# Attention 2: half the filler masks, the first half's sums and values ahead of the second half's maxima on PE; attention 3: exp table ahead of the value copy

## Chip, cores and metric

One Trainium2 chip, 8 cores, one image a core; no core waits for another. The metric is the device time in microseconds (us) of the slowest core. PE is TensorE, DVE is VectorE, ACT is ScalarE, POOL is GpSimd, SP is SyncE.

## What is computed

Each image is 64 channels of 16 x 16 pixels (256 tokens of 64 numbers). Six residual steps follow one another, so the whole kernel is one long chain:

```
x = x + conv(groupnorm(x))                     # masked rank-8 1x1 convolution
x = x + attention1(groupnorm(x))               # one head, not causal
t = tokens(x)
t = t + attention2(layernorm(t))               # 8 query heads, 4 key heads of 8, rotary, causal
t = t + mixture2(layernorm(t))                 # 8 experts, the top 2, gelu(x W1 + b1) W2 + b2
t = t + attention3(layernorm(t))               # one head of 64, causal
t = t + mixture3(layernorm(t))                 # layernorm again inside, 8 experts, the top 2
```

In attention 2 the part that matters here is, for the query tokens of one half:

```
scores = q @ k.T / sqrt(8); scores += causal mask
p      = exp(scores - max over keys)
out    = (p @ v) / sum(p);  t = t + out @ Wo.T
```

## The kernel before

The 256 tokens are two halves of 128 (half 0 and half 1). Every engine has one program written out by hand, and semaphores tie them together; each engine issues in that order, so what stands in a program is the order of the work.

**Attention 2 on PE.** Scores are made twice. First with the queries on the partitions, so that DVE can take the largest score of each query (`largest`, L1182 to L1188; half 0 reads 4 PSUM banks, half 1 reads 8 half banks). DVE writes the maxima as extra rows into `b_QK`; PE turns them (`with_maxima`, L842), ACT (half 0, L1046) or DVE (half 1, L1194) copies the result to `b_QM`, and PE makes the scores again with the keys on the partitions and the maxima already taken off (L852 for half 0, L883 for half 1). ACT takes the exponentials in three pieces of 128 x 1024 (`b_P`, L1051): piece 0 is half 0 with its own keys, pieces 1 and 2 are half 1 with the keys of half 0 and of half 1. `weighted` (L859) multiplies a piece with ones (`sums`: the denominators) or with V (`values`). DVE takes the reciprocal of the sums (`b_R`, L1198), multiplies (`b_on`, L1203), and `projected` (L872) applies Wo. Then come the residual, a layer norm on DVE and POOL, and its transpose on PE (L334), which opens mixture 2.

**Fillers.** Where PE would wait, the program puts work whose result nobody uses: `keep_warm` multiplies zeros with 512 columns (L252), and around the maxima PE writes causal masks several times into banks whose real mask is written once anyway (`causal_mask`, L789, 256 columns). The table `WARM` (L598) holds how many; `first_maxima` counts rounds of three masks after the maxima of half 0, `second_maxima` those after half 1.

**Half 1 of attention 3 on ACT.** After the four gelus of mixture 3's half 0 (L477) ACT copies the values out of PSUM (`third_value`, L1065), loads the exp table by way of a one-column activation on `warm` (L1074), takes the exponentials (`single_exp`, L372), loads the gelu table back (L1076), and copies the gates of mixture 3's half 0 (`mix_gates_out`, L547). Its next work is the gelus of half 1.

Of the kernel before, what the change touches and what calls it, by code (L numbers as in the profile page):

```python
# [19 lines left out]
F16 = mybir.dt.float16  # L20
U32 = mybir.dt.uint32
ALU = mybir.AluOpType
ACT = mybir.ActivationFunctionType
# [3 lines left out]
C, HW = 64, 256  # L27
DUP, HALF = 2, 2
PX = HW // HALF
RANK = 8  # L30
NJ = RANK // 2
NH, NKV, HD = 8, 4, 8
PAR = NH // NKV
# [60 lines left out]
def build(nc, a, out):  # L94
    with ExitStack() as ctx:
        def sb(name, shape, dt=F32):
            return ctx.enter_context(nc.sbuf_tensor(name, shape, dt))
# [3 lines left out]
        def bank(i):  # L101
            return PS[:, i, :]
# [13 lines left out]
        def part(pack, name):  # L116
            return packs[pack][:, columns(pack, name)]
# [6 lines left out]
        identh = sb("identh", [128, 128], F16)  # L124
        mask_mn = sb("mask_mn", [128, 128], BF16)
        mask_nm = sb("mask_nm", [128, 128], BF16)
# [3 lines left out]
        warm = sb("warm", [128, 8])  # L130
# [44 lines left out]
        QT, QM, KT = sb("b_QT", [128, HALF, PAR, PX], F16), sb("b_QM", [128, HALF, PAR, PX], F16), sb("b_KT", [128, HALF, PX], F16)  # L175
# [29 lines left out]
        ld, s, n, b = Signals(), Signals(), Signals(), Signals()  # L205
# [140 lines left out]
        def half_rows(h):  # L346
            return slice(C * h, C * h + C)

        def scores_of(at, causal, keys):
            return bank(at)[:, HW:HW + keys] if causal else bank(at)[:, 0:keys]  # L350
# [18 lines left out]
        def single_exp(act, w, g, h, at, causal):  # L369
            keys = PX * (h + 1) if causal else HW  # L370
            act.wait_ge(g.nmx, h + 1)
            act.activation(w.P[:, h, 0:keys], scores_of(at, causal, keys), ACT.Exp, bias=w.nmx[:, h:h + 1],  # L372
                           accum_out=w.den[:, h:h + 1]).then_inc(g.p, 1)
# [99 lines left out]
        def mix_gelu(act, l, h, p):  # L473
            k = (EP + 1) * h + p
            act.wait_ge(m[l].h, EP * h + p + 1)
            at = HID_BANK[k % 2]
            act.activation(mix[l].hid[:, h, p, :, :, :].rearrange("p r c x -> p r (c x)"), PS[:, at:at + 2, 0:CH * PX], ACT.Gelu)\  # L477
                .then_inc(m[l].hid, 1)
# [65 lines left out]
        def mix_gates_out(act, l, h):  # L544
            k = (EP + 1) * h + EP
            act.wait_ge(m[l].g_ps, h + 1)
            act.activation(mix[l].gb[:, h, :, :].rearrange("p a x -> p (a x)"), bank(HID_BANK[k % 2]), ACT.Copy).then_inc(m[l].gb, 1)  # L547
# [42 lines left out]
        def rows(g):  # L590
            return slice(ROW * g, ROW * g + ROW)

        def par_px(x):
            return x.rearrange("p (r x) -> p r x", r=PAR)
# [1 line left out]
        A1_SCORES = (4, 7)  # L596

        WARM = {"start": 10, "image": 4, "second_image": 5, "second_norm": 6, "first_rows": 3, "first_probabilities": 3, "first_turned": 1,  # L598
                "second_input": 2, "second_rows": 2, "first_maxima": 4, "second_maxima": 1, "first_sums": 3, "mixture_input": 1,
                "mixture_rows": 1, "projection": 1, "third_query": 1, "third_probabilities": 1, "third_values": 2, "third_products": 2,  # L600
                "third_scores": 2, "third_turned": 1}
        FILLS = 15
# [97 lines left out]
        def _(pe):  # L700
# [6 lines left out]
            for j in range(NJ):  # L707
                pe.wait_ge(s.xm, j + 1)
                for h in range(HALF):
                    last = pe.matmul(bank(4)[half_rows(h), 0:PX], conv_w[:, j, :], xm[:, j, PX * h:PX * h + PX],  # L710
                                     start=(j == 0), stop=(j == NJ - 1), skip_group_check=True)
# [12 lines left out]
            for h in range(HALF):  # L724
                last = pe.matmul(bank(0)[half_rows(h), 0:PX], part("attn1", "wq1")[half_rows(h), :], xn1[half_rows(h), :], start=True, stop=True)
# [6 lines left out]
            for h in range(HALF):  # L732
                last = pe.matmul(bank(5 + h)[:, 0:C], xn1[half_rows(h), :], wvo[half_rows(h), :], start=True, stop=True)
# [8 lines left out]
            for l, name in enumerate(("wg2", "wg3")):  # L742
                last = pe.matmul(bank(0)[0:C, HW + E * l:HW + E * l + E], center[:, :], part("prep", name)[0:RAW, :], start=True, stop=True,
                                 skip_group_check=True)
# [5 lines left out]
            for h in range(HALF):  # L750
                last = pe.matmul(bank(5 + h)[:, 0:C], X1c[half_rows(h), :], ident[half_rows(h), half_rows(h)], start=True, stop=True)
# [26 lines left out]
            for h in range(HALF):  # L778
                pe.matmul(bank(2 + h)[:, 0:QK * HD], x[half_rows(h), PX * h:PX * h + PX], part("attn1", "wqkv")[half_rows(h), 0:QK * HD],
                          start=True, stop=True).then_inc(b.qkv_ps, 1)  # L780
            for h in range(HALF):
                last = pe.matmul(bank(6 + h)[:, 0:NKV * HD], x[half_rows(h), PX * h:PX * h + PX], part("attn1", "wqkv")[half_rows(h), QK * HD:],
                                 start=True, stop=True)
# [4 lines left out]
            def causal_mask(to, mask):  # L788
                pe.matmul(to, ident16[:, :], mask[:, :].unsqueeze(1).to_broadcast([128, PAR, 128]), start=True, stop=False,  # L789
                          skip_group_check=True)  # L790
# [18 lines left out]
            heads = QK16[:, :, :, :].rearrange("p h (k g) d -> p h k (g d)", g=NKV)  # L809
            pe.wait_ge(b.lo, 2)  # L810
            pe.wait_ge(b.copies, 2)
            for h in range(HALF):
                for r in range(PAR):
                    last = pe.transpose(bank(2).bitcast(F16)[:, HW * h + PX * r:HW * h + PX * r + PX], heads[:, h, r, :], identh[:, :])
# [5 lines left out]
            for g in range(NKV):  # L820
                for r in range(PAR):
                    last = pe.matmul(bank(4 + g)[:, PX * r:PX * r + PX], QT[rows(g), 0, r, :], KT[rows(g), 0, :],  # L822
                                     start=False, stop=True, skip_group_check=True)
# [3 lines left out]
            for pair in ((2, 3), (0, 1)):  # L827
# [4 lines left out]
                for g in pair:  # L832
                    for r in range(PAR):
                        last = pe.matmul(bank(g)[:, HW * r:HW * r + HW], QT[rows(g), 1, r, :], KT[rows(g), :, :].rearrange("p h x -> p (h x)"),
                                         start=False, stop=True, skip_group_check=True)
            last.then_inc(b.s, 1)


            def with_maxima(h, at):
                pe.wait_ge(b.mx, h + 1)  # L840
                for r in range(PAR):
                    last = pe.transpose(bank(at).bitcast(F16)[:, PX * r:PX * r + PX], heads[:, h, r, :], identh[:, :])  # L842
                last.then_inc(b.qM_ps, 1)

            with_maxima(0, 4)
            for _ in range(WARM["first_maxima"]):
                for g in range(1, NKV):
                    causal_mask(par_px(bank(4 + g)[:, 0:HW]), mask_nm)
            pe.wait_ge(b.qM[0], 1)
            causal_mask(par_px(bank(4)[:, 0:HW]), mask_nm)  # L850
            for g in range(NKV):
                last = pe.matmul(par_px(bank(4 + g)[:, 0:HW]), KT[rows(g), 0, :], QM[rows(g), 0, :, :],  # L852
                                 start=False, stop=True, skip_group_check=True)
            last.then_inc(b.st, 1)
            def weighted(to, lhs, u, start, stop):

                for r in range(PAR):
                    for g in range(NKV):
                        last = pe.matmul(to[rows(g), 0:PX], lhs(r, g), P2[:, u, g, r, :], start=(start and r == 0),  # L859
                                         stop=(stop and r == PAR - 1), skip_group_check=True)  # L860
                return last

            def values(k):
                return lambda r, g: V2[:, k, r, g, :]
# [4 lines left out]
            def projected(h):  # L869

                pe.wait_ge(b.on, h + 1)
                pe.matmul(bank(PROJ_BANK[h])[:, 0:C], on2[:, h, :], part("attn2", "wo2"), start=True, stop=True).then_inc(b.y, 1)  # L872


            with_maxima(1, 0)
            for _ in range(WARM["second_maxima"]):
                for g in range(1, NKV):
                    causal_mask(par_px(bank(g)[:, HW:]), mask_nm)
            pe.wait_ge(b.qM[1], 1)
            causal_mask(par_px(bank(0)[:, HW:]), mask_nm)  # L880
            for k in range(HALF):
                for g in range(NKV):
                    last = pe.matmul(par_px(bank(g)[:, HW * k:HW * k + HW]), KT[rows(g), k, :], QM[rows(g), 1, :, :],  # L883
                                     start=False, stop=True, skip_group_check=True)
            last.then_inc(b.st, 1)


            pe.wait_ge(b.ex, 1)
            weighted(bank(6), sums, 0, True, True).then_inc(b.den, 1)
            weighted(bank(5), values(0), 0, True, True).then_inc(b.o, 1)  # L890
            keep_warm(pe, 4, WARM["first_sums"])
            projected(0)
            pe.wait_ge(b.ex, 2)
# [101 lines left out]
        def _(act):  # L995
# [67 lines left out]
            def third_value(h):  # L1063
                act.wait_ge(g3.v_ps, h + 1)
                act.activation(a3.v[:, h, :], bank(X3_BANK[h])[:, PX:PX + C], ACT.Copy).then_inc(g3.v, 1)  # L1065
# [4 lines left out]
            act.activation(warm[:, 4:5], warm[:, 0:1], ACT.Gelu)  # L1070
            for p in range(EP):
                mix_gelu(act, 1, 0, p)
            third_value(1)
            act.activation(warm[:, 5:6], warm[:, 0:1], ACT.Exp)  # L1074
            single_exp(act, a3, g3, 1, S3_BANK[1], True)
            act.activation(warm[:, 6:7], warm[:, 0:1], ACT.Gelu)  # L1076
            mix_gates_out(act, 1, 0)
            for p in range(EP):
                mix_gelu(act, 1, 1, p)
            mix_gates_out(act, 1, 1)  # L1080
# [343 lines left out]
```

## Time and profile before

| | us |
|---|---|
| median of 3 runs | 79.28 (79.24 to 79.46) |
| the profiled execution, its own time | 79.75 |
| its span on the slowest core (core 2) | 77.8 |
| spans of the eight cores | 76.1 to 77.8 |
| PE busy | 69.1 (89%) |
| DVE busy | 41.1 (53%) |
| ACT busy | 33.5 (43%) |

The span runs from the first to the last instruction of a core; the rest of the time lies around it. A busy share says little here: fillers count as busy PE time. What matters is the chain of work that ended last and the rows around two places, 29 to 38 us (the second part of attention 2) and 60 to 69 us (half 1 of attention 3). All start times below are us from the span's start on core 2.

### The profile page before, as it was taken

What the parts mean: (1) busy time and instruction counts of PE and PEld (TensorE: products, weight loads), DVE (VectorE), ACT (ScalarE), POOL (GpSimd) and SP (SyncE); (2) the same over time, 40 slices, a digit from 0 to 9 for tenths busy, and PEclk for the clock granted to TensorE, in tenths of its full rate; (3) what the DMA queues carried; (4) which work ended last, traced back from release to release, by engine and by line L of the source; (5) the groups of instructions that cost most, each with busy time, mean ns of one, the idle gap of its engine ahead of it and who ended that gap; (6) DMA issues with size and microseconds to landing.
All of it is one profiled execution on the core that took longest, in us unless ns stands there. A gap on an engine that the chain in (4) does not pass through costs nothing.

```text
span 77.8 us, 1819 instructions; the slowest of 8 cores (76.1 to 77.8 us)
## 1 busy us (share of the span) xinstructions
PE 69.1 (89%) x701; PEld 44.8 (58%) x701; DVE 41.1 (53%) x165; ACT 33.5 (43%) x71; POOL 16.0 (21%) x47
## 2 busy tenths in 40 slices
PE   3995799998999999498999999999989989699980
PEld 1321444574526537257587888685677649488780
DVE  0007857345756589545575357435855756672350
ACT  4300006436163531589065435958226993165300
POOL 6606405704220000000205002200211501420000
PEclk9999999999999999999999999999999999999999
DMA  0899999200690000000000000000000000000001
GB/s 4 138 330 280 290 176 198 55 0 8 168 369 11 4 0 0 0 13 0 0 0 8 0 0 0 0 0 0 8 0 0 0 0 8 0 0 4 0 0 34
DMA packets 2104, 4.10 MB, mean 53 GB/s; under 512 B 656, under 2 KB 1200, under 8 KB 1968
## 3 DMA queue, kind: packets, MB, share of 16 engines
q1 hardware_dynamic: 1952, 3.86, 18.8%
q10 hardware_dynamic: 144, 0.13, 0.7%
q8 instruction: 5, 0.08, 0.4%
q14 instruction: 3, 0.02, 0.1%
HBM read 3.91 MB, written 0.07 MB: 51 GB/s over the span
## 4 chain that ended last, share of the span: by engine, by line
PE 59%; DVE 18%; DMA 7%; ACT 5%; POOL 4%; issue 4%; DVEq 0%
PE PS L469 12%; PE PS L562 8%; DMA Xg<-in_x_dram 7%; PE PS L252 6%; PE PS L579 5%; PE PS L540 4%; PE PS L859 3%; DVE b_top L1182 3%; PE PS L427 3%; PE PS L334 2%; POOL ln_rstd L315 2%; PE PS L710 2%; PE PS L401 2%; ACT L1074 2%; PE PS L789 2%
## 5 line engine op out<-in xcount | busy, mean ns | idle before, releaser
L252 PE MATMUL PS<-zeros 128*128 128x512 bf16 x51 | 16.3, 431 | 1.4 <-POOL zeros L634 1.3
L477 ACT ACTIVATE m_hid<-PS 128x512 f32<-128x512 f32 x16 | 9.4, 597 | 12.5 <-PE PS L469 12.1
L469 PE MATMUL PS<-ln_xT,w 64*128 64x128 f32 x128 | 11.0, 295 | 1.1 <-DVE ln_xT L341 0.6
L315 POOL TENSOR_TENSOR ln_rstd<-ln_var,nhalf 128x1 f32<-128x1 f32 x8 | 4.4, 552 | 34.5 <-DVE ln_var L291 25.0
L469 PEld LDWEIGHTS PS<-ln_xT,w 64*128 64x128 f32 x128 | 8.7, 187 | 3.1 <-issue 1.3
L562 PE MATMUL PS<-m_hid,w 128*64 128x128 f32 x128 | 9.8, 281 | 0.0
L252 PEld LDWEIGHTS PS<-zeros 128*128 128x128 bf16 x51 | 4.7, 107 | 8.4 <-issue 4.3
L562 PEld LDWEIGHTS PS<-m_hid,w 128*64 128x64 f32 x128 | 6.8, 136 | 1.5 <-issue 0.5
L573 DVE SCALAR_TENSOR_TENSOR m_tmp<-PS,pack_prep,m_gb 128x128 f32<-128x128 f32 x16 | 5.0, 345 | 3.0 <-ACT m_gb L547 2.6
L579 PE MATMUL PS<-pack_late,m_tmp 128*128 128x64 f32 x32 | 4.5, 279 | 0.0
L579 PEld LDWEIGHTS PS<-pack_late,m_tmp 128*128 128x128 f32 x32 | 4.0, 193 | 0.8 <-DVE m_tmp L573 0.5
L325 DVE TENSOR_SCALAR ln_x<-T,ln_mv,ln_rstd 128x128 f32<-128x128 f32 (+1 forms) x8 | 2.8, 345 | 3.1 <-POOL ln_rstd L315 2.9
L1051 ACT ACTIVATE b_P<-PS,score_scale 128x1024 f32<-128x1024 f32 x3 | 3.2, 1112 | 2.4 <-PE PS L852 1.3
L540 PE MATMUL PS<-pack_gn,m_gate 128*64 128x128 f32 x64 | 4.3, 276 | 0.0
L1182 DVE TENSOR_REDUCE b_top<-PS 128x8 f32<-128x1024 f32 (+1 forms) x2 | 3.5, 1760 | 0.8 <-PE PS L822 0.5
L1001 ACT ACTIVATE wvo<-PS 128x64 f32<-128x64 f32 x1 | 0.2, 223 | 8.6 <-PE PS L719 8.6
L341 DVE COPY ln_xT<-PS 128x128 f32<-128x128 f32 x7 | 2.0, 292 | 3.4 <-PE PS L334 3.4
L434 ACT ACTIVATE w<-PS 128x512 f32<-128x512 f32 x4 | 2.4, 592 | 3.4 <-PE PS L421 2.3
L547 ACT ACTIVATE m_gb<-PS 128x512 f32<-128x512 f32 x4 | 2.4, 598 | 3.3 <-PE PS L540 3.3
L1100 DVE BATCH_NORM_STATS2 stats<-Xg 128x6 f32<-128x512 f32 x1 | 0.7, 696 | 5.9 <-DMA Xg<-in_x_dram 5.9
L540 PEld LDWEIGHTS PS<-pack_gn,m_gate 128*64 128x64 f32 x64 | 3.5, 137 | 0.2
L510 POOL TENSOR_TENSOR m_ex<-euler,m_gap 128x1 f32<-128x1 f32 x4 | 2.2, 548 | 6.5 <-DVE m_gap L498 6.5
(201 smaller groups left out, 112.2 us busy)
## 6 DMA issues: line engine op xcount, KB each, us to landing
w1raw<-in_w_dram SPq DMA_DIRECT2D x2, 512.0 KB, 9.9
w<-in_w_dram SPq DMA_DIRECT2D x2, 512.0 KB, 5.3
pack_mask<-in_mask_dram SPq DMA_DIRECT2D x2, 256.0 KB, 5.5
Xg<-in_x_dram SPq DMA_DIRECT2D x1, 320.0 KB, 5.1
pack_attn<-in_attn_dram SPq DMA_DIRECT2D x1, 290.0 KB, 6.2
pack_attn<-in_attn_dram SPq DMA_DIRECT2D x1, 176.0 KB, 7.2
pack_late<-in_late_dram SPq DMA_DIRECT2D x1, 160.0 KB, 7.6
pack_conv<-in_conv_dram ACTq DMA_DIRECT2D x1, 130.0 KB, 5.3
```

The costliest lines, as they stand in the source:

```text
L252: pe.matmul(bank(at), zeros[:, 0:128], zeros[:, :], start=True, stop=True, skip_group_check=True)
L315: gp.tensor_tensor(lrstd[:, i, h:h + 1], lvar[:, i, h, 0:1], nhalf[:, 0:1], ALU.pow).then_inc(n.rstd, 1)
L325: dve.tensor_scalar(xn[i][:, h, :, 0:used], twice(T[i][:, h, 0:used]), mv[:, i, h, 0:1], lrstd[:, i, h:h + 1], ALU.subtract, ALU.mult).the ...
L434: act.activation(w1[l][:, 2 * k:2 * k + 2, :].rearrange("p a x -> p (a x)"), bank(k), ACT.Copy).then_inc(s.w1, 1)
L469: last = pe.matmul(bank(HID_BANK[k % 2] + r)[:, PX * c:PX * c + PX], w1[l][half_rows(r), p, 128 * c:128 * c + 128], xT[NORM[l]][half_rows( ...
L477: act.activation(mix[l].hid[:, h, p, :, :, :].rearrange("p r c x -> p r (c x)"), PS[:, at:at + 2, 0:CH * PX], ACT.Gelu)\
L540: last = pe.matmul(bank(HID_BANK[k % 2])[half_rows(r), PX * p:PX * p + PX], expert, ident, start=True, stop=True, skip_group_check=True)
L562: last = pe.matmul(y_at(h, p)[C * r:C * r + C, :], w2[l][:, e, c, :], mix[l].hid[:, h, p, r, c, :], start=(c == 0), stop=(c == CH - 1), sk ...
L573: dve.scalar_tensor_tensor(out=w.tmp[:, h, p, :], in0=y_at(h, p), scalar=bias, in1=w.gb[:, h, p, :], op0=ALU.add, op1=ALU.mult).then_inc(m ...
L579: last = pe.matmul(bank(SUM_BANK[h])[:, 0:C], mix[l].tmp[:, h, p, :], part("late", "fold"), start=(p == 0), stop=(p == EP - 1), skip_group ...
L1051: act.activation(P2[:, u, :, :, :].rearrange("p g r x -> p g (r x)"), PS[:, at:at + NKV, cols], ACT.Exp, scale=score_scale[:, 0:1])\
L1182: ch.step(dve.tensor_reduce(top2[:, h, :, :].rearrange("p r g -> p g r"), scores, AX.X, ALU.max))
```

## The change

Three edits, with nothing else moved. (1) `first_maxima` goes from 4 rounds to 2, so six of the twelve filler masks after the maxima of half 0 go. (2) PE does the sums of piece 0 before it turns the maxima of half 1, and the values of piece 0 right behind that turn, ahead of the filler masks and the second scores of half 1; before, both stood behind those scores. The wait for the first exponentials moves with the sums. The helper functions are only moved up in the file. (3) On ACT the exp table is loaded ahead of the value copy of half 1 of attention 3, and the copy of the gates goes ahead of the load of the gelu table.

```diff
-        ... "first_maxima": 4, "second_maxima": 1, "first_sums": 3, ...
+        ... "first_maxima": 2, "second_maxima": 1, "first_sums": 3, ...
...
             last.then_inc(b.st, 1)
+            pe.wait_ge(b.ex, 1)
+            weighted(bank(6), sums, 0, True, True).then_inc(b.den, 1)
             with_maxima(1, 0)
+            weighted(bank(5), values(0), 0, True, True).then_inc(b.o, 1)
             for _ in range(WARM["second_maxima"]):
...
             last.then_inc(b.st, 1)
-            pe.wait_ge(b.ex, 1)
-            weighted(bank(6), sums, 0, True, True).then_inc(b.den, 1)
-            weighted(bank(5), values(0), 0, True, True).then_inc(b.o, 1)
             keep_warm(pe, 4, WARM["first_sums"])
             projected(0)
...
+            act.activation(warm[:, 5:6], warm[:, 0:1], ACT.Exp)
             third_value(1)
-            act.activation(warm[:, 5:6], warm[:, 0:1], ACT.Exp)
             single_exp(act, a3, g3, 1, S3_BANK[1], True)
+            mix_gates_out(act, 1, 0)
             act.activation(warm[:, 6:7], warm[:, 0:1], ACT.Gelu)
-            mix_gates_out(act, 1, 0)
```

On PE, in the second part of attention 2, the order before is this (L842 turns the maxima, L789 are masks, L852 and L883 the second scores of half 0 and half 1, L859 sums and values, L252 fillers, L872 the projection of half 0):

```order
L842 MATMUL PS<-identh,b_QK 128x128 x2
L789 MATMUL PS<-mask_nm,ident 128x256 x13
L852 MATMUL PS<-b_QM,b_KT 128x256 x4
L842 MATMUL PS<-identh,b_QK 128x128 x2
L789 MATMUL PS<-mask_nm,ident 128x256 x4
L883 MATMUL PS<-b_QM,b_KT 128x256 x8
L859 MATMUL PS<-b_P,b_ones 32x128 x8
L859 MATMUL PS<-b_P,b_V 32x128 x8
L252 MATMUL PS<-zeros 128x512 x3
L872 MATMUL PS<-pack_attn,b_on 128x64
```

And now (the same lines have other numbers: 842 is 861, 852 is 871, 883 is 885, 859 is 843, 872 is 856):

```order
L861 MATMUL PS<-identh,b_QK 128x128 x2
L789 MATMUL PS<-mask_nm,ident 128x256 x7
L871 MATMUL PS<-b_QM,b_KT 128x256 x4
L843 MATMUL PS<-b_P,b_ones 32x128 x8
L861 MATMUL PS<-identh,b_QK 128x128 x2
L843 MATMUL PS<-b_P,b_V 32x128 x8
L789 MATMUL PS<-mask_nm,ident 128x256 x4
L885 MATMUL PS<-b_QM,b_KT 128x256 x8
L252 MATMUL PS<-zeros 128x512 x3
L856 MATMUL PS<-pack_attn,b_on 128x64
```

Six masks are gone, the eight sums stand ahead of the turn of half 1's maxima, and the eight values between that turn and its masks.

On ACT, from the gelus of mixture 3's half 0 on, before:

```order
L477 ACTIVATE m_hid<-PS 128x512 x4
L1065 ACTIVATE a_v<-PS 128x64
L1074 ACT_TABLE_LOAD
L1074 ACTIVATE warm<-warm 128x1
L372 ACTIVATE a_P,a_den<-PS,a_nmx 128x256
L1076 ACT_TABLE_LOAD
L1076 ACTIVATE warm<-warm 128x1
L547 ACTIVATE m_gb<-PS 128x512
```

And now:

```order
L477 ACTIVATE m_hid<-PS 128x512 x4
L1072 ACT_TABLE_LOAD
L1072 ACTIVATE warm<-warm 128x1
L1064 ACTIVATE a_v<-PS 128x64
L372 ACTIVATE a_P,a_den<-PS,a_nmx 128x256
L547 ACTIVATE m_gb<-PS 128x512
L1076 ACT_TABLE_LOAD
L1076 ACTIVATE warm<-warm 128x1
```

The exp table goes one activation up, the gelu table one activation down; the number of table loads is the same.

## Rows read from the trace of the kernel before

**Rows 1.** The page: span, granted clock in 40 slices, last chain by engine.

```profile
span 77.8 us, 1819 instructions; the slowest of 8 cores (76.1 to 77.8 us)
...
PEclk9999999999999999999999999999999999999999
...
PE 59%; DVE 18%; DMA 7%; ACT 5%; POOL 4%; issue 4%; DVEq 0%
```

**Rows 2.** Chain that ended last, 28 to 39 us: start, length, engine and line.

```profile
31.87 0.20 DVE b_QK L1188
...
34.05 0.97 DVE b_R L1198
...
35.46 0.43 PE PS L872 x2
35.89 1.88 PE PS L859 x64
```

**Rows 3.** Timeline, second scores: start, us, engine, line, out<-in, count [idle before].

```profile
29.28 1.35 PEld L789 LDWEIGHTS PS<-mask_nm,ident 128*128 128x128 bf16 x13
...
29.54 0.38 ACT L1046 ACTIVATE b_QM<-PS 128x256 f16<-128x256 f16 x1 [1.03 <-PE PS L842]
30.85 0.10 PEld L852 LDWEIGHTS PS<-b_QM,b_KT 32*128 32x128 f16 x4 [0.21 <-issue]
...
31.25 1.11 ACT L1051 ACTIVATE b_P<-PS,score_scale 128x1024 f32<-128x1024 f32 x1 [1.33 <-PE PS L852]
...
32.12 0.11 PEld L842 LDWEIGHTS PS<-identh,b_QK 128*128 128x128 f16 x2 [1.17 <-DVE b_QK L1188]
...
32.44 0.29 DVE L1194 COPY b_QM<-PS 128x256 f16<-128x256 f16 x1 [0.38 <-PE PS L842]
...
33.01 0.40 PE L883 MATMUL PS<-b_QM,b_KT 32*128 32x256 f16 x8
```

**Rows 4.** Timeline, from the sums of half 0 to the next layer norm.

```profile
33.34 0.64 PE L859 MATMUL PS<-b_P,b_ones 128*32 128x128 f32 x16
33.46 2.12 ACT L1051 ACTIVATE b_P<-PS,score_scale 128x1024 f32<-128x1024 f32 x2 [1.09 <-PE PS L883]
...
33.80 0.62 PE L859 MATMUL PS<-b_P,b_V 128*32 128x128 f32 x16
...
34.35 0.82 PE L252 MATMUL PS<-zeros 128*128 128x512 bf16 x3
...
37.16 0.62 PE L859 MATMUL PS<-b_P,b_V 128*32 128x128 f32 x16
37.49 0.34 DVE L325 TENSOR_SCALAR ln_x<-T,ln_mv,ln_rstd 128x126 f32<-128x126 f32 x1 [0.67 <-POOL ln_rstd L315]
...
37.71 0.39 PE L252 MATMUL PS<-zeros 128*128 128x512 bf16 x1
```

**Rows 5.** Timeline, half 1 of attention 3 on ACT, with DVE's maxima.

```profile
60.10 0.60 ACT L477 ACTIVATE m_hid<-PS 128x512 f32<-128x512 f32 x1 [0.31 <-PE PS L469]
...
60.81 0.22 ACT L1065 ACTIVATE a_v<-PS 128x64 f32<-128x64 f32 x1
...
61.05 1.28 ACT L1074 ACT_TABLE_LOAD   x1
...
61.69 0.42 DVE L367 TENSOR_REDUCE a_nmx<-PS 128x1 f32<-128x256 f32 x1
...
62.35 0.20 ACT L1074 ACTIVATE warm<-warm 128x1 f32<-128x1 f32 x1
62.45 0.46 ACT L372 ACTIVATE a_P<-PS,a_nmx 128x256 f32<-128x256 f32 x1
...
65.86 0.60 ACT L547 ACTIVATE m_gb<-PS 128x512 f32<-128x512 f32 x1 [1.35 <-PE PS L540]
...
68.47 1.25 ACT L477 ACTIVATE m_hid<-PS 128x512 f32<-128x512 f32 x2 [2.01 <-PE PS L469]
```

**Rows 6.** Timeline of weight loads at the start: one filler of 512 columns.

```profile
2.13 0.15 PEld L252 LDWEIGHTS PS<-zeros 128*128 128x128 bf16 x1 [0.27 <-issue]
```

More of the change, by code:

```diff
@@ L598, in build @@
         WARM = {"start": 10, "image": 4, "second_image": 5, "second_norm": 6, "first_rows": 3, "first_probabilities": 3, "first_turned": 1,
-                "second_input": 2, "second_rows": 2, "first_maxima": 4, "second_maxima": 1, "first_sums": 3, "mixture_input": 1,
+                "second_input": 2, "second_rows": 2, "first_maxima": 2, "second_maxima": 1, "first_sums": 3, "mixture_input": 1,
                 "mixture_rows": 1, "projection": 1, "third_query": 1, "third_probabilities": 1, "third_values": 2, "third_products": 2,
@@ L836, in _, with weighted, values, sums @@
             last.then_inc(b.s, 1)
+            def weighted(to, lhs, u, start, stop):
+                for r in range(PAR):
+                    for g in range(NKV):
+                        last = pe.matmul(to[rows(g), 0:PX], lhs(r, g), P2[:, u, g, r, :], start=(start and r == 0),
+                                         stop=(stop and r == PAR - 1), skip_group_check=True)
+                return last
+            def values(k):
+                return lambda r, g: V2[:, k, r, g, :]
+            def sums(r, g):
+                return ones2[:, r, :]
+            def projected(h):
+                pe.wait_ge(b.on, h + 1)
+                pe.matmul(bank(PROJ_BANK[h])[:, 0:C], on2[:, h, :], part("attn2", "wo2"), start=True, stop=True).then_inc(b.y, 1)
             def with_maxima(h, at):
@@ L854, in _ @@
             last.then_inc(b.st, 1)
[L855 to L864, printed above, removed]
-            def sums(r, g):
-                return ones2[:, r, :]
-            def projected(h):
-                pe.wait_ge(b.on, h + 1)
-                pe.matmul(bank(PROJ_BANK[h])[:, 0:C], on2[:, h, :], part("attn2", "wo2"), start=True, stop=True).then_inc(b.y, 1)
+            pe.wait_ge(b.ex, 1)
+            weighted(bank(6), sums, 0, True, True).then_inc(b.den, 1)
             with_maxima(1, 0)
+            weighted(bank(5), values(0), 0, True, True).then_inc(b.o, 1)
             for _ in range(WARM["second_maxima"]):
```

## The prediction, made before the changed kernel ran

> **What bounds the kernel now.** I read the page first: the last chain is 59% PE and 18% DVE [rows 1], so the kernel is one serial chain that passes from engine to engine, and only what lies on it counts. Then I read that chain piece by piece through attention 2. After the maxima of half 1 are written (31.87 to 32.07) it passes the turn, the copy, the second scores and the sums of half 0, and then stands on DVE: the reciprocal of those sums runs from 34.05 to 35.02, the projection of half 0 follows at 35.46, and the 32 `weighted` products of half 1 (64 instructions) from 35.89 [rows 2]. So the *finished* half 0 holds up half 1: on PE the projection stands ahead of half 1's products. The reader should see next that ACT is not the bound there: its two exponentials of half 1 are over at 33.46 + 2.12 = 35.58 [rows 4], and the products of the second of them (piece 2) need it only some 0.9 us after PE has begun those of piece 1. The granted clock is at full speed in all 40 slices [rows 1]. In attention 3 the bound is ACT: the maxima are there at 61.69 + 0.42 = 62.11, but the exponentials start at 62.45, behind the table load [rows 5].
>
> **Part 1, fewer masks.** Thirteen masks load in 1.35 us, 0.104 us each; six fewer are 0.63 us. The last one waits for the copy of the maxima, over at 29.92, and would stand in the queue at 29.90, so that copy costs about 0.06 more. Before, the second scores of half 0 began at 30.85 and the exponentials 0.40 later, at 31.25 [rows 3]. Now they begin at about 30.22 and 30.62, and the exponentials are over at 30.62 + 1.11 = 31.73. In the old order this gives nothing, since nobody on the chain waited for piece 0; its worth is that part 2 can use it.
>
> **Part 2, sums and values moved up.** PE waits for those exponentials and starts the sums at 31.78 (0.05 from an end to the waiting load, as from 32.07 to 32.12 [rows 2, 3]). Queued behind this new wait stand the turn of half 1's maxima and with it everything of half 1, so it must be priced. Two groups of eight products are 33.80 - 33.34 = 0.46 apart, and such a group followed by a full-array product takes 34.35 - 33.80 = 0.55 [rows 4]. So the turn starts at 32.33 instead of 32.12: 0.21 late. Before, the second scores came 33.01 - 32.12 = 0.89 after the turn [rows 3], which the copy on DVE set. Now PE does turn (0.20 with the change of tile shape), values (0.55), three masks (3 x 0.104), the last mask and the change to the scores' shape (0.21): 1.28 us, and the copy (over 0.61 after the turn starts) is hidden. That is 0.39 more. The second scores of half 1 start at 33.61, **0.60 late**.
>
> What this buys: the sums are over before 32.5, so DVE takes the reciprocal right behind its copy, which now ends about 32.94. By the old distances (34.05 to 35.46, 1.41 in all) half 0 could be projected from about 34.3. PE itself is later: scores 33.61, 0.33 for them, three fillers of 0.21, projection at about 34.6 (35.46 before). So the reciprocal leaves the chain, and what is late next is ACT: the exponentials of half 1 start 0.45 after the scores (33.46 - 33.01), at 34.06, and are over at 36.18. PE does piece 1's 16 products before that (piece 1's exponentials end about 35.17; 35.22 + 0.92 = 36.14), waits until 36.23, and then does sums (0.46) and values (0.55) of piece 2, which brings the filler ahead of the layer norm's transpose to 37.24. Before it stood at 37.71 [rows 4]. **Gain 0.47 us.** Another way to the same number: had the new bound held before, that filler would have stood at 33.01 + 0.45 + 2.12 + 0.05 + 1.01 = 36.64, 1.07 ahead of 37.71; the 0.60 is paid out of that 1.07. The layer norm of half 0 is no bound: it was over 37.83 - 35.46 = 2.37 after the projection [rows 2, 4], so now at about 37.0, against a transpose at about 37.45. From there both kernels have the same order, with PE, DVE and ACT in a chain that no DMA or other queue enters, so the shift should arrive whole.
>
> The dearest unknown here is the change of tile shape on PE, of which there are three more on the chain (sums to turn, turn to values, values to masks). The rows give one price: eight values followed by the same shape would take 0.46, followed by a full-array filler they take 0.55, so about 0.1 extra for each change [rows 4], which I have taken. Bounds: none (0.3 more gain, 0.77), and a wait until the product ahead has ended: the last value ends at 33.80 + 0.62 = 34.42, 0.07 after the filler's start at 34.35 [rows 4], so 0.07 longer each, 0.2 less gain, 0.27. So the next shape starts a little before the product ahead is over. The Trainium skill (TensorEngine Tiling (Array Packing), Key Properties) says that a change of tiling mode drains TensorE; a full drain would be the second bound, the row shows less than that.
>
> **Part 3, attention 3.** The fourth gelu is over at 60.70, so the load starts at 60.72 instead of 61.05 and ends at 62.00; the one-column activation follows at 62.02, the copy 0.10 after it (62.35 to 62.45) at 62.12, and the exponentials behind that. Start to start a small activation takes 0.12 if the next overlaps it, 0.24 if not (60.81 to 61.05) [rows 5]. So they start at 62.24 to 62.36; the maxima allow 62.16. I take 62.25, **gain 0.20 us**, with bounds 0.09 and 0.29. PE has its filler done by 62.6 and waits for these exponentials, so the gain passes on. The gelu table is loaded behind the gates' copy, which ends at 66.46: 66.48 to 67.76 and 0.1 for the small activation, against a gelu that is ready at 68.47 [rows 5]. This costs nothing, by a cover of 0.6 us; all these times move together.
>
> **Sum.** 0.47 + 0.20 = 0.67 us. The profiled execution took 79.75 us for a span of 77.8; it becomes 79.08 and 77.1. Against the median of the runs, 79.28, that is 78.61 us (-0.85%). A measurement here tells about 0.3% (0.24 us) from no change.
>
> **Rivals.**
> - *The clock falls* (ends slower). PE now stands idle from about 30.5 to 31.78, 1.3 us, behind only 0.75 us of masks; before it was 1.0 us behind 1.4 us of masks, and the granted clock held at the upper level, 2.4 GHz [rows 1]. Should it fall to 1.2 GHz there, everything on PE takes twice as long: the fillers at the start are 0.15 + 0.27 = 0.42 apart [rows 6], against (0.82 - 0.39) / 2 = 0.21 for those at 34.35 [rows 4], which shows the ratio. From 31.78 to the second scores' end PE has some 1.8 us on the chain, so 1.8 more: 78.61 + 1.8 = 80.4 if it hits the slowest core; the others have 0.6 to 1.7 us to spare, so one hit on them gives 79 to 80.4. It decides from the point where the clock drops before 33 us on such a core. For it: less PE work in that stretch than anywhere nearby. Against: the clock is full throughout before. Chance 0.08.
> - *Half 1's delay eats the gain.* If the new stretch from wait to scores costs 1.07 instead of 0.60, attention 2 gives nothing and 79.1 is left. That needs the exponentials of piece 0 or the changes of shape to cost 0.47 more than the rows; without the mask cut it would be so (the sums 0.6 later: 79.2). Chance 0.05.
> - *Attention 3 does not move*, because PE or DVE is late there for a reason hidden by ACT: 78.8. Chance 0.05.
> - *The gelu table load holds ACT for longer than its 1.28 us.* If for twice that, 2.56, the gelus of half 1 come at 66.48 + 2.56 + 0.1 = 69.14 instead of 68.47, 0.67 late, and 79.28 is left. Against: the small activation at 62.35 follows 0.02 behind the load's end (61.05 + 1.28), and the load 0.02 behind the copy [rows 5]. Chance 0.02. The Trainium skill (ScalarE: Activation LUTs, What ACT_TABLE_LOAD costs) gives 1283 ns for the load and about 1380 ns more for a drain; the trace agrees with the first and shows nothing of the second.
>
> **How the numbers follow.** The forecast, with its bounds, has 0.80. Its own bounds are 0.27 + 0.09 = 0.36 and 0.77 + 0.29 = 1.06, so 78.22 to 78.92; the low end needs both extremes, and I cut it to 78.30. For the third rival and the run to run spread of 0.1 the high end goes to 78.95. Faster by over 0.3% (under 79.04): forecast and third rival, 0.85. Within 0.3%: the second and the fourth, and a clock hit on a core with room (0.01), 0.08. Slower: the rest of the first, 0.07.
>
> **What would show it.** In the trace after: exponentials of piece 0 at 30.6; sums at 31.8; turn at 32.3; reciprocal right behind DVE's copy at about 32.9 with no wait for the sums; second scores at 33.6 (0.60 later); exponentials of half 1 from 34.06, PE waiting for them before piece 2; the filler at 37.24. In attention 3 exponentials 0.20 earlier than the shift of the rest, and the gelus of half 1 with no wait for a table. It is wrong if the second scores come after 34.1, if the granted clock is under 1.00 between 31 and 36, or if the exponentials of attention 3 do not start earlier than the rest.

## The result, and the profile after

| | before | changed |
|---|---|---|
| median of 7 runs | 79.35 us (79.20 to 79.51) | 78.94 us (78.54 to 79.22) |
| ratio | | 0.9943, 95% interval 0.9915 to 0.9970 |
| profiled execution, span of the slowest core | 79.75, 77.8 | 79.22, 77.3 |

The changed kernel is 0.45 us (0.57%) faster by the ratio, with an interval from 0.24 to 0.67 us. A second comparison, among the experiments, gives 0.63 us (interval 0.43 to 0.83).

The page of the changed kernel answers to [rows 1]: span, granted clock in 40 slices, chain by engine.

```profile
span 77.3 us, 1807 instructions; the slowest of 8 cores (75.7 to 77.3 us)
...
PEclk9999999999999999999999999999999999999997
...
PE 59%; DMA 12%; DVE 9%; ACT 9%; issue 3%; POOL 2%; SPq 2%; DVEq 0%; ACTq 0%
```

DVE's share of the chain falls from 18% to 9%, ACT's rises from 5% to 9%. The slowest core is another one (core 1, before core 2), and 12% of its chain is now a load at the start of the kernel (`pack_attn`), which the change does not touch. The 7 in the last slice of the clock lies behind PE's work. So starts are compared from one event on: the first turn of the maxima (L842 before, L861 after). It stands 0.07 us ahead of the first mask load, 29.28 before [rows 3] and 29.39 after. I call it the *anchor*; it is at 29.21 before and 29.32 after.

The timeline of the changed kernel from there, which answers to [rows 3, 4]:

```profile
29.39 0.78 PEld L789 LDWEIGHTS PS<-mask_nm,ident 128*128 128x128 bf16 x7
...
30.70 1.11 ACT L1050 ACTIVATE b_P<-PS,score_scale 128x1024 f32<-128x1024 f32 x1 [0.68 <-PE PS L871]
...
31.87 0.65 PE L843 MATMUL PS<-b_P,b_ones 128*32 128x128 f32 x16 [1.28 <-ACT b_P L1050]
...
32.44 0.11 PEld L861 LDWEIGHTS PS<-identh,b_QK 128*128 128x128 f16 x2 [0.20 <-issue]
...
32.66 0.38 PEld L843 LDWEIGHTS PS<-b_P,b_V 128*32 128x32 f32 x16
...
32.98 0.95 DVE L1197 RECIPROCAL b_R<-PS 128x128 f32<-128x128 f32 x1
33.23 0.33 PEld L789 LDWEIGHTS PS<-mask_nm,ident 128*128 128x128 bf16 x4 [0.20 <-issue]
...
33.78 0.40 PE L885 MATMUL PS<-b_QM,b_KT 32*128 32x256 f16 x8
...
34.23 2.12 ACT L1050 ACTIVATE b_P<-PS,score_scale 128x1024 f32<-128x1024 f32 x2 [2.42 <-PE PS L885]
...
36.40 0.38 PEld L843 LDWEIGHTS PS<-b_P,b_ones 128*32 128x32 f32 x16 [0.19 <-ACT b_P L1050]
...
37.42 0.39 PE L252 MATMUL PS<-zeros 128*128 128x512 bf16 x1
...
37.96 0.29 DVE L341 COPY ln_xT<-PS 128x128 f32<-128x128 f32 x1 [0.92 <-PE PS L334]
```

The reader should see three things. The reciprocal (32.98) no longer waits for anything; before, 34.05 to 35.02 of the chain was this instruction [rows 2]. PE stands idle for 1.28 us ahead of the sums, and again for the exponentials of piece 2 (36.40, released by ACT). And the second scores come 33.78 - 29.32 = 4.46 after the anchor, before 33.01 - 29.21 = 3.80: 0.66 late. The filler ahead of the layer norm's transpose stands at 8.10 from the anchor, before at 8.50: attention 2 has become 0.40 us shorter. The experiments use the step behind it, DVE's copy of the transpose (`ln_xT`, L341): 37.96 - 29.32 = 8.64 here, and 9.03 or 9.04 before, in this row:

```profile
38.25 0.29 DVE L341 COPY ln_xT<-PS 128x128 f32<-128x128 f32 x1 [0.42 <-PE PS L334]
```

Attention 3 of the changed kernel on ACT, which answers to [rows 5]:

```profile
59.80 0.60 ACT L477 ACTIVATE m_hid<-PS 128x512 f32<-128x512 f32 x1 [0.31 <-PE PS L469]
...
60.42 1.28 ACT L1072 ACT_TABLE_LOAD   x1
...
61.82 0.21 ACT L1064 ACTIVATE a_v<-PS 128x64 f32<-128x64 f32 x1
61.93 0.47 ACT L372 ACTIVATE a_P<-PS,a_nmx 128x256 f32<-128x256 f32 x1
...
65.96 1.28 ACT L1076 ACT_TABLE_LOAD   x1
...
67.95 1.25 ACT L477 ACTIVATE m_hid<-PS 128x512 f32<-128x512 f32 x2 [0.49 <-PE PS L469]
```

From the fourth gelu to the exponentials it is 61.93 - 59.80 = 2.13, before 62.45 - 60.10 = 2.35: 0.22 less. The exponentials start 0.11 behind the start of the small copy, so the two overlap. The gelus of half 1 still wait for PE and not for the table, with 0.49 us of idle left ahead of them.

Over the stretch from the anchor to the last residual (L587) it is 46.45 us before and 45.82 after. All eight cores show both numbers within 0.01 us: **the chain is 0.63 us shorter on every core**. What differs between cores and runs is the anchor's own place: 27.53 to 29.21 us over the eight cores before, 27.75 to 29.32 after.

### The profile page after: what moved, and what is told of

The parts are those of the page before. It is cut to its first block, busy times and chain, and to the rows that moved or that the text cites. A ratio compares the mean times of both kernels' runs of the same rounds, so it can differ in the third digit from the quotient of the medians.

```text
span 77.3 us, 1807 instructions; the slowest of 8 cores (75.7 to 77.3 us)
## 1 busy us (share of the span) xinstructions
PE 67.8 (88%) x695; PEld 44.1 (57%) x695; DVE 41.3 (53%) x165; ACT 33.5 (43%) x71; POOL 15.8 (20%) x47
## 4 chain that ended last, share of the span: by engine, by line
PE 59%; DMA 12%; DVE 9%; ACT 9%; issue 3%; POOL 2%; SPq 2%; DVEq 0%; ACTq 0%
PE PS L469 12%; DMA pack_attn<-in_attn_dram 12%; PE PS L562 8%; PE PS L252 6%; PE PS L579 5%; PE PS L843 4%; PE PS L540 4%; ACT b_P L1050 3%; PE PS L789 3%; PE PS L427 3%; PE PS L334 2%; ACT m_hid L477 2%; POOL ln_rstd L315 2%; PE PS L401 2%; ACT L1072 2%
## 5 line engine op out<-in xcount | busy, mean ns | idle before, releaser
L252 PE MATMUL PS<-zeros 128*128 128x512 bf16 x51 | 15.7, 419 | 1.3 <-POOL zeros L634 1.3
L252 PEld LDWEIGHTS PS<-zeros 128*128 128x128 bf16 x51 | 4.7, 106 | 7.8 <-issue 4.2
L341 DVE COPY ln_xT<-PS 128x128 f32<-128x128 f32 x7 | 2.0, 291 | 3.9 <-PE PS L334 3.9
```

What stands on the lines that cost most here:

```text
L252: pe.matmul(bank(at), zeros[:, 0:128], zeros[:, :], start=True, stop=True, skip_group_check=True)
```

## The experiments

**1. Part 3 alone.** The kernel before, with the ACT edit.

```diff
+            act.activation(warm[:, 5:6], warm[:, 0:1], ACT.Exp)
             third_value(1)
-            act.activation(warm[:, 5:6], warm[:, 0:1], ACT.Exp)
             single_exp(act, a3, g3, 1, S3_BANK[1], True)
+            mix_gates_out(act, 1, 0)
             act.activation(warm[:, 6:7], warm[:, 0:1], ACT.Gelu)
-            mix_gates_out(act, 1, 0)
```

> The kernel before with only the ACT edit of attention 3 (exp table ahead of the value copy, copy of the gates ahead of the gelu table). Theory (the two parts are independent and add up): from the first turn of the maxima to the copy of the layer norm's transpose everything is as before (9.03 us after that turn); from the fourth gelu of mixture 3's half 0 to the exponentials 2.12 us instead of 2.36, and all behind it 0.23 us earlier; time 79.35 - 0.23 = 79.1. Rival (the measured 0.41 us is less than the 0.63 by which the chain shortened because one part gives nothing when alone or is given back): exponentials 0.23 earlier but the last residual less than 0.1 earlier, time 79.3 or more.

Measured 79.26 us against 79.34, ratio 0.9978 (0.9958 to 0.9998). Its timeline on ACT:

```profile
59.80 0.60 ACT L477 ACTIVATE m_hid<-PS 128x512 f32<-128x512 f32 x1 [0.31 <-PE PS L469]
...
61.92 0.47 ACT L372 ACTIVATE a_P<-PS,a_nmx 128x256 f32<-128x256 f32 x1
```

2.12 us as expected, attention 2 as before (copy of the transpose 9.03 behind the anchor), and 46.22 us from the anchor to the last residual instead of 46.45: 0.23 less, all of it kept. The measured 0.17 us (0.02 to 0.33) includes that. The rival falls.

**2. The cut alone.**

```diff
-        ... "first_maxima": 4, ...
+        ... "first_maxima": 2, ...
```

> The kernel before with first_maxima 2 instead of 4, nothing else. Theory (piece 0's exponentials were not on the chain, so the cut alone gives nothing): they start 1.38 us after the first turn of the maxima instead of 2.04, while the second scores of half 1 stay at 3.79, the projection of half 0 at 6.24 and the copy of the transpose at 9.03; granted clock 1.00 throughout. Rival (the cut carries the gain of attention 2): the copy of the transpose comes 0.3 us or more earlier.

One run: 79.87 us, against 79.34. The rival is wrong, since no core's copy of the transpose comes earlier, and so is the theory where it has the granted clock at 1.00. The exponentials of piece 0 do start at 1.38, but on five of the eight cores the granted clock falls. Busy times by stretch (columns: stretch, length, busy us and count of PE, PEld, DVE, ACT, POOL, then granted clock, DMA share, GB/s), cores 0 and 2 of this kernel:

```profile
core 0: us, PE busy (x) PEld busy (x) DVE busy (x) ACT busy (x) POOL busy (x), PEclk, DMA share, GB/s
28.00:31.00 3.00, 1.37 (x17) 0.81 (x13) 2.67 (x3) 1.50 (x2) 0.00 (x0) 1.00 0.00 0
31.00:33.00 2.00, 1.99 (x26) 1.02 (x30) 0.29 (x1) 0.33 (x1) 0.00 (x0) 0.56 0.03 8
33.00:35.00 2.00, 2.00 (x31) 1.19 (x23) 1.20 (x2) 1.98 (x3) 0.00 (x0) 0.58 0.01 4
...
core 2: us, PE busy (x) PEld busy (x) DVE busy (x) ACT busy (x) POOL busy (x), PEclk, DMA share, GB/s
28.00:31.00 3.00, 1.36 (x16) 0.88 (x15) 2.67 (x3) 1.50 (x2) 0.00 (x0) 1.00 0.00 0
31.00:33.00 2.00, 1.94 (x46) 1.29 (x46) 0.43 (x2) 0.73 (x1) 0.00 (x0) 1.00 0.04 8
```

Two cores with nearly the same busy time ahead of it: on core 0 the clock goes to its lower level (1.2 of 2.4 GHz) shortly after 31 us, on core 2 it stays. Where it stays (cores 2, 5, 6), the copy of the transpose is at 9.03 or 9.04 behind the anchor, as before: on the chain the cut alone gives nothing. Where it falls, the copy comes at 9.80 to 10.07, 0.77 to 1.04 us late. In this kernel PE is idle for 1.64 us ahead of the turn of half 1; in the changed kernel the sums end the idle after 1.28.

**3. The new order without the cut**, and attention 3 as before.

```diff
-        ... "first_maxima": 2, ...
+        ... "first_maxima": 4, ...
```

> The changed kernel with first_maxima back at 4 and attention 3 as before: the new order on PE alone. Theory (the delay of half 1's scores is paid out of 1.07 us in which PE waited for the reciprocal; without the cut the sums start 0.66 us later): sums 3.2 us after the first turn of the maxima, second scores at 5.12 (3.79 before, 4.46 in the changed kernel), copy of the transpose at 9.29 instead of 9.03, so 0.26 us slower than before, time 79.6. Rival (the reordering gives its gain by itself, by taking the reciprocal off the chain): copy of the transpose at 8.64, time 79.0.

Measured 79.60 us against 79.34, ratio 1.0031 (1.0013 to 1.0050): slower. Its timeline:

```profile
29.03 0.28 PE L861 MATMUL PS<-identh,b_QK 128*128 128x128 f16 x2
...
31.07 1.11 ACT L1050 ACTIVATE b_P<-PS,score_scale 128x1024 f32<-128x1024 f32 x1 [1.33 <-PE PS L871]
...
32.24 0.65 PE L843 MATMUL PS<-b_P,b_ones 128*32 128x128 f32 x16 [1.28 <-ACT b_P L1050]
...
34.15 0.40 PE L885 MATMUL PS<-b_QM,b_KT 32*128 32x256 f16 x8
...
38.33 0.29 DVE L341 COPY ln_xT<-PS 128x128 f32<-128x128 f32 x1 [0.91 <-PE PS L334]
```

Second scores 5.12 behind the anchor (29.03), the copy at 9.30 (9.29 on most cores), 0.26 later than before. So this order pays only with the cut, and the cut gives nothing without it.

**4. Values behind the second scores.** The changed kernel, with one line moved.

```diff
             with_maxima(1, 0)
-            weighted(bank(5), values(0), 0, True, True).then_inc(b.o, 1)
...
             last.then_inc(b.st, 1)
+            weighted(bank(5), values(0), 0, True, True).then_inc(b.o, 1)
             keep_warm(pe, 4, WARM["first_sums"])
```

> The changed kernel with the values of piece 0 put back behind the second scores of half 1; the sums stay ahead of the turn. Theory (what delays half 1's scores beyond the copy of the maxima is the 0.58 us of values in front of the masks, with two changes of tile shape): second scores 4.01 us after the first turn of the maxima instead of 4.46, exponentials of half 1 from 4.46; the projection of half 0 then waits for the values and three fillers and comes at about 5.6 instead of 5.23; PE, no longer ACT, bounds piece 2, and the copy of the transpose comes at about 8.45 instead of 8.64, a gain of 0.2 us over the changed kernel, time 78.75. Rival (the values are free where they stand, hidden by DVE's copy of the maxima): second scores at 4.4 or later, copy of the transpose no earlier than 8.64.

Measured 78.29 us against 79.34, ratio 0.9857 (0.9833 to 0.9881). Its timeline, anchor at 28.78:

```profile
32.79 0.40 PE L884 MATMUL PS<-b_QM,b_KT 32*128 32x256 f16 x8
...
33.24 2.12 ACT L1050 ACTIVATE b_P<-PS,score_scale 128x1024 f32<-128x1024 f32 x2 [1.97 <-PE PS L884]
...
34.18 0.37 PEld L856 LDWEIGHTS PS<-pack_attn,b_on 128*128 128x128 f32 x2 [0.15 <-DVE b_on L1202]
34.36 0.33 PE L856 MATMUL PS<-pack_attn,b_on 128*128 128x64 f32 x2
34.62 0.38 PEld L843 LDWEIGHTS PS<-b_P,b_V 128*32 128x32 f32 x16
...
37.05 0.29 DVE L341 COPY ln_xT<-PS 128x128 f32<-128x128 f32 x1 [0.42 <-PE PS L334]
```

Second scores at 4.01, as expected, and the copy of the transpose at 8.27 where 8.45 was expected, 0.36 ahead of the changed kernel. The last residual comes 45.46 after the anchor, 0.99 less than before. The projection's first product comes at 5.58, as expected (about 5.6); what was off is the way from it to the copy, 2.69 where 2.85 was expected. About 0.10 of that is seen in the rows: the projection's weights are loaded 0.18 ahead of its product (34.18), while a filler still runs, and the products of half 1 follow the product after 0.26. Before, load and product started together at 35.46, and the products of half 1 followed after 0.36:

```profile
35.46 0.30 PEld L872 LDWEIGHTS PS<-pack_attn,b_on 128*128 128x128 f32 x2 [0.78 <-DVE b_on L1203]
35.46 0.43 PE L872 MATMUL PS<-pack_attn,b_on 128*128 128x64 f32 x2 [0.29 <-DVE b_on L1203]
...
35.82 0.38 PEld L859 LDWEIGHTS PS<-b_P,b_V 128*32 128x32 f32 x16
```

The remaining 0.06 is in the expectation itself: by the distance of the kernel before (9.03 - 6.24 = 2.79) it would have been 8.39. This order was not run without the cut; by the 0.66 us of experiment 3 it would keep some 0.1 of its 0.76 us in attention 2, an estimate.

**5. And one filler less ahead of the projection.**

```diff
-        ... "first_sums": 3, ...
+        ... "first_sums": 2, ...
```

> The kernel with the values behind the second scores (e4_values_behind), and two fillers instead of three ahead of the projection of half 0. Theory (there PE, not ACT, bounds piece 2, and the third filler puts the projection 0.18 us behind the product it waits for): projection's first product 5.40 us after the first turn instead of 5.58, copy of the transpose 8.15 to 8.2 instead of 8.27, time 78.2. Rival (the projection is bound by DVE's division, so a filler costs nothing): copy of the transpose at 8.27, and the same time.

Measured 78.14 us against 79.19, ratio 0.9874 (0.9850 to 0.9897). Its timeline (anchor at 28.56):

```profile
33.96 0.43 PE L856 MATMUL PS<-pack_attn,b_on 128*128 128x64 f32 x2
...
36.76 0.29 DVE L341 COPY ln_xT<-PS 128x128 f32<-128x128 f32 x1 [0.42 <-PE PS L334]
```

The projection's first product is at 5.40 instead of 5.58 and the copy at 8.19 or 8.20 instead of 8.27: 0.07 less although the product is 0.18 earlier, since its weight load no longer runs ahead of it (both at 33.96). It is 45.38 us from the anchor to the last residual. The two whole-kernel comparisons (4 and 5) can't tell 0.07 us apart; the chain can. This is the best version found, 1.3% under the kernel before.

**6. No masks of `first_maxima` at all** after the maxima of half 0. This kernel leaves out more than fillers: banks 5 to 7 get their mask from one round of `first_maxima`, so one of the rounds is real work. Of the twelve masks before nine were spare, and of the six of the changed kernel three.

```diff
-        ... "first_maxima": 2, ...
+        ... "first_maxima": 0, ...
```

> The changed kernel with first_maxima 0: the twelve filler masks are all gone, so banks 5 to 7 get no mask there and the scores of half 0 are wrong in the upper triangle. Theory (ACT's copy of the maxima sets the second scores of half 0 already with two rounds, so more cuts bring nothing): exponentials of piece 0 at 1.37 us after the first turn as with two rounds, and the idle of PE ahead of the sums unchanged at 1.28. Clock theory (what the fillers hold is the granted clock; with the cut alone it fell to half between 31.1 and 32.1 us on five cores): it falls on one or more cores here, and copies of the transpose come 0.5 us or more later on those. Rival (only the length of the idle stretch counts, 1.64 us there, 1.28 here): clock 1.00 on all cores.

One run: 80.29 us, against 79.19. Mean granted clock of the first four cores of this kernel (0.948 to 0.978 over all eight):

```profile
core 0: 77.5 us, clock 0.978
core 1: 78.1 us, clock 0.978
core 2: 77.6 us, clock 0.978
core 3: 77.6 us, clock 0.948
```

The clock falls on all eight cores, and the copy of the transpose comes at 9.72 to 10.65 instead of 8.63, 1.1 to 2.0 us late. The exponentials of piece 0 are at 1.38 wherever the clock was still up then. PE's wait ahead of the sums is 1.28 us, as in the changed kernel; on core 3 the clock is down from 28.57 us on, ahead of that wait. So the length of the idle stretch alone does not decide, what PE did ahead of it counts too.

**7. The gelu table ahead of the gates' copy again.**

```diff
+            act.activation(warm[:, 6:7], warm[:, 0:1], ACT.Gelu)
             mix_gates_out(act, 1, 0)
-            act.activation(warm[:, 6:7], warm[:, 0:1], ACT.Gelu)
```

> The changed kernel with the gelu table loaded ahead of the copy of the gates again, as in the kernel before. Theory (the load is covered by 0.5 us either way): from the exponentials of attention 3's half 1 to the gelus of half 1 6.02 to 6.03 us as in both kernels, nothing changes. Rival (the place of the load matters): that distance changes by over 0.05 us.

One run: 78.58 us. From the exponentials to the gelus of half 1:

```profile
61.23 0.47 ACT L372 ACTIVATE a_P<-PS,a_nmx 128x256 f32<-128x256 f32 x1
...
67.25 1.25 ACT L477 ACTIVATE m_hid<-PS 128x512 f32<-128x512 f32 x2 [2.01 <-PE PS L469]
```

6.02 us, as in both kernels (67.95 - 61.93, and 68.47 - 62.45 [rows 5]). The place of this load is worth nothing either way.

**8. One round of masks instead of two.**

```diff
-        ... "first_maxima": 2, ...
+        ... "first_maxima": 1, ...
```

> The changed kernel with first_maxima 1 instead of 2, three masks less. Theory (six masks were already what ACT's copy of the maxima allows, so fewer bring nothing, and the clock is what they hold): exponentials of piece 0 at 1.38 us after the first turn as with two rounds, and the granted clock falls to half between 30.5 and 32.5 us on some cores but fewer than all eight, with copies of the transpose over 0.5 us later there. Rival (two rounds have room to spare): clock 1.00 on all cores and copy of the transpose at 8.63.

One run: 80.35 us, against 79.24. Stretches of cores 0 and 1 of this kernel:

```profile
core 0: us, PE busy (x) PEld busy (x) DVE busy (x) ACT busy (x) POOL busy (x), PEclk, DMA share, GB/s
...
31.00:33.00 2.00, 2.00 (x33) 1.06 (x32) 1.45 (x3) 0.37 (x1) 0.00 (x0) 1.00 0.03 8
...
core 1: us, PE busy (x) PEld busy (x) DVE busy (x) ACT busy (x) POOL busy (x), PEclk, DMA share, GB/s
...
31.00:33.00 2.00, 2.00 (x34) 1.19 (x33) 0.86 (x3) 0.00 (x0) 0.00 (x0) 0.50 0.00 0
```

The clock falls on seven of eight cores, and their copies come at 9.66 to 10.09 (8.63 on core 0). The theory held: two rounds are needed and one is too little, so the change left no room to spare.

**9. The changed kernel once more.**

> The changed kernel once more, to measure its time beside the kernel before more narrowly. Theory (the shortening of the chain, 0.63 us on each core, is the whole effect, and the 0.41 us of the first comparison is scatter of the slowest core's start): 0.55 to 0.7 us faster, 78.7 us, and the granted clock 1.00 until PE's work ends on all cores. Rival (part of it is given back outside the chain that was compared, in how the stores land or in a clock that falls in some executions): again 0.4 us faster, or a core whose clock falls between 31 and 36 us.

Measured 78.59 us against 79.19, ratio 0.9920 (0.9895 to 0.9946). 45.82 or 45.83 us from the anchor to the last residual on every core, the granted clock at its upper level until PE's work is over on all of them. The rival falls: 0.63 us is the effect (ratio 0.9921), which lies inside both intervals.

## Why the prediction was right, and where it was not

**What bounds the kernel, and where the gain comes from: right.** The reciprocal left the chain, the exponentials of half 1 took its place, and PE waits for them ahead of piece 2. Experiment 3 shows the account that was drawn up (a delay of half 1's scores paid out of 1.07 us): with the sums 0.66 us later the gain of 0.40 turns into a loss of 0.26.

**Part 2: mis-sized by 0.07 us.** Predicted: second scores 0.60 late, gain 0.47. Measured: 0.66 to 0.67 late, gain 0.40. The term that failed is the way from the turn to the scores: predicted 1.28, measured 33.78 - 32.44 = 1.34. The turn with its change of tile shape took 0.22 (0.20 predicted), the values 0.57 (0.55), the masks with the change to the scores 0.55 (0.52). The sums' start, the turn 0.21 late, and the piece from the scores to the filler (3.64 measured, 3.63 predicted) held.

**The changes of tile shape.** About 0.1 us extra each is what the rows had given, and a little over 0.1 is what came. The Trainium skill (TensorEngine Tiling (Array Packing), Key Properties) has them drain TensorE. Had each waited for the product's end, the gain would have been 0.27, the second bound of the prediction; the trace shows 0.40, so no full drain.

**Part 1: right in the changed kernel, wrong by itself.** "In the old order this gives nothing" holds on the chain, but left out the clock: alone, the cut lost 0.77 to 1.04 us on five cores (experiment 2).

**Part 3: right,** 0.23 for 0.20: the small copy overlaps the exponentials almost wholly. Moving the gelu table costs nothing (experiment 7), with 0.49 us of cover left. The fourth rival had no case: both table loads took 1.28 us and the next activation came 0.01 to 0.02 behind.

**The clock rival** did not happen in the changed kernel, but it was nearer than a chance of 0.08 says: one round less and it happens on seven cores (experiment 8). Its price, 1.8 us, was high for most cores: where the clock fell, the copy of the transpose came 1.0 to 1.5 us late in experiment 8 and 1.1 to 2.0 in experiment 6. Its reason was right in kind: little work ahead of the wait, then a long wait. The argument against it, a clock that is full throughout before, read the page too trustingly: the first fillers of the kernel before are 0.43 us apart up to 5.1 us and 0.22 from 6.1 us on, so PE ran at the lower level at first, although all slices of the page show 9.

**The time.** Predicted 78.61 us and 0.67 us of gain; 78.94 and 78.59 in the two comparisons, 0.63 us in the chain. The first comparison fell short by what the cores' starts scatter, not by a mechanism: the chain is as short in both. It lies 0.01 us inside the stated range (up to 78.95), and that is luck, as is the closeness of 78.59 to 78.61: part 2 was taken 0.07 us too large and part 3 0.03 too small, and the kernel before stood at 79.35 and 79.19 in the two comparisons, not at 79.28.

## What to carry to other kernels

An instruction that has to wait for another engine can still be moved ahead on PE, if what is queued behind it has a known slack: write down what waited before (here 1.07 us) and what the move costs (0.66), and look for the smallest piece that does the job. Here the sums alone were enough to free the reciprocal; the values, moved with them, cost 0.36 us and bought nothing. Fillers are no dead weight: count what PE does in the microseconds around a wait before any of it is cut, and read the granted clock of every core afterwards, since one core out of eight sets the time.

## What the runs showed of the hardware that I had not expected

The granted clock fell in a program that keeps PE busy most of the time, at a wait of no more than 1.3 to 1.6 us. With six masks ahead of a wait of 1.28 us it did not fall in the 13 runs of the changed kernel, nor in the 12 of experiments 4, 5 and 7 (no core's mean granted clock is under 0.991, and a fall shows as 0.979 or less). With three masks it fell on seven of eight cores, with none on all eight, and with six masks and a wait of 1.64 us on five, each in one run. More masks are no warrant: one of the 12 runs of experiment 3's kernel, with twelve masks, has a core at 0.979 (82.11 us), and one of the 23 runs of the kernel before beside experiments 1 to 4 a core at 0.978 (80.62 us). Neither has a trace, so where the clock fell in them is not known. Cores with the same program and the same stretch of work part ways (experiment 2, cores 0 and 2), so one core at full clock proves nothing for the others. The eight sums of piece 0 show the two levels: 0.65 us from first start to last end at 31.87 in the changed kernel, 1.08 us on core 1 of experiment 8:

```profile
30.87 1.08 PE L843 MATMUL PS<-b_P,b_ones 128*32 128x128 f32 x16 [1.28 <-ACT b_P L1050]
```

And the stretch from the anchor to the last residual repeats within 0.02 us over the eight cores of every traced kernel where the clock stayed up, while the time of the kernel scatters by 0.3 us and more with the loads at the start. For a change that touches one place, the distance between two events of the chain tells apart what the whole time can't.
